# Transposes of the next batch's norm in a feed-forward phase: one chunk behind each of four blocks, in place of four chunks behind one

## What was changed

`norm_t_` gets a chunk number. The schedule calls it for chunk 0 behind `down` in block 8, for chunk 1 in block 9, chunk 2 in block 10 and chunk 3 in block 11, where it was called once, for all four, in block 10. The waits for the norm, for the scale and bias and for the split of the batch before are made with chunk 0. The wait for the PSUM bank stays with each chunk. The instructions themselves, and their number, stay the same. ScalarE's copies move in the same way, as it walks the same schedule. The first batch's norm is still transposed in one place.

```diff
@@ -1534,15 +1534,16 @@
                         down(b, f - mlag)
                     if after and f == 6:
                         norm_in(b + 1)
-                    if after and f == 10:
-                        norm_t_(b + 1)
+                    if after and 0 <= f - mlag - 5 < KC:
+                        norm_t_(b + 1, f - mlag - 5)
                 if after:
                     norm_split(b + 1)
                 for f in range(NF - mlag, NF):
                     down(b, f)
                 finish(b)
             weights(0, KC)
-            norm_t_(0)
+            for ch in range(KC):
+                norm_t_(0, ch)
             norm_split(0)
             entry(0, True, True)
             with eng.Fori(1, B - 1) as b:
@@ -1609,13 +1610,13 @@
                 if first == 0:
                     act.wait_ge(b_in, 32)
 
-            def norm_t_(b):
-                act.wait_ge(nm.mod_done.sem, nm.mod_done.at(b, 1))
-                act.wait_ge(nm.low.sem, nm.low.at(b, 0))
-                for ch in range(KC):
-                    act.wait_ge(norm_t.sem, norm_t.at(b, ch + 1))
-                    act.activation(full[:, ch, :], norm_ps[ch % 2][:, :], ACT.Identity, bias=bf["mod"][:, 1, ch, :],
-                                   scale=bf["mod"][:, 0, ch, :]).then_inc(full_done.sem, 1)
+            def norm_t_(b, ch):
+                if ch == 0:
+                    act.wait_ge(nm.mod_done.sem, nm.mod_done.at(b, 1))
+                    act.wait_ge(nm.low.sem, nm.low.at(b, 0))
+                act.wait_ge(norm_t.sem, norm_t.at(b, ch + 1))
+                act.activation(full[:, ch, :], norm_ps[ch % 2][:, :], ACT.Identity, bias=bf["mod"][:, 1, ch, :],
+                               scale=bf["mod"][:, 0, ch, :]).then_inc(full_done.sem, 1)
 
             def up(b, f):
                 act.wait_ge(hidden.sem, hidden.at(b, f + 1))
@@ -1670,13 +1671,13 @@
             for q in (norm_t, hidden, summed):
                 pe.sem_inc(q.sem, q.credit)
 
-            def norm_t_(b):
-                pe.wait_ge(nm.normed.sem, nm.normed.at(b, TT))
-                for ch in range(KC):
-                    pe.wait_ge(full_done.sem, full_done.at(b, ch - 1))
-                    for t in range(TT):
-                        last = pe.transpose(norm_ps[ch % 2][:, t * P:(t + 1) * P], bf["x"][:, t, ch * P:(ch + 1) * P], k.ident[:, :])
-                    last.then_inc(norm_t.sem, 1)
+            def norm_t_(b, ch):
+                if ch == 0:
+                    pe.wait_ge(nm.normed.sem, nm.normed.at(b, TT))
+                pe.wait_ge(full_done.sem, full_done.at(b, ch - 1))
+                for t in range(TT):
+                    last = pe.transpose(norm_ps[ch % 2][:, t * P:(t + 1) * P], bf["x"][:, t, ch * P:(ch + 1) * P], k.ident[:, :])
+                last.then_inc(norm_t.sem, 1)
 
             def up(b, f):
                 if is_first(b) and f % KC == 0:
```

## The program it belongs to

```python
xm = _ln(x, norm2_w) * (1 + sc_mlp) + sh_mlp            # per batch: 512 tokens x 512
h = jax.nn.gelu(xm @ mlp_W1 + mlp_b1, approximate=True)  # 512 x 2048
mlp_out = h @ mlp_W2 + mlp_b2                            # 512 x 512
return x + g_mlp * mlp_out
```

## The kernel as it stood

| what | before |
|---|---|
| median of 3 runs | 2710.27 us (2707.38 to 2710.29) |
| profiled execution, its own time | 2709.89 us |
| profiled execution, span | 2708.2 us |
| PE busy (TensorE matmuls and transposes) | 2485.3 us, 92% |
| DVE busy (VectorE) | 1555.7 us, 57% |
| ACT busy (ScalarE) | 1262.4 us, 47% |
| POOL busy (GpSimd) | 999.8 us, 37% |
| granted TensorE clock over the span | 0.96 of full speed |
| first and last transpose of the feed-forward (L1678) | start at 1956.0 and 2569.7 us |

### Profiler output for the unedited kernel

The page is one execution under the profiler, slowest core; times in us unless marked ns, Lnnn a source line. Parts: engine busy times, 40 slices in busy tenths (PEclk is TensorE's granted clock), DMA queues, the critical chain, the costliest instruction groups (busy, mean ns, idle before and its releaser), DMA issues. The chain is left out here.

```text
span 2708.2 us, 45389 instructions
## 1 busy us (share of the span) xinstructions
PE 2485.3 (92%) x13712; PEld 1858.5 (69%) x13712; DVE 1555.7 (57%) x4076; ACT 1262.4 (47%) x2712; POOL 999.8 (37%) x1234
## 2 busy tenths in 40 slices
PE   7789999768999999999998699999699999999997
PEld 4367676456776767767675467776478888888886
DVE  3168787556666566666665377777455424442442
ACT  1155555248687777868777345454241111111110
POOL 0024444336666566665665224444301101110111
PEclk9889999979999999999999889999899999999999
DMA  9511221243232332323232212212232001100100
GB/s 274 147 64 57 79 76 57 76 132 93 77 86 73 95 98 62 106 67 93 71 93 79 67 56 69 97 66 85 73 115 78 20 31 50 51 19 32 50 35 16
DMA packets 129476, 207.43 MB, mean 77 GB/s; under 512 B 39902, under 2 KB 40671, under 8 KB 129263
## 3 DMA queue, kind: packets, MB, share of 16 engines
q1 hardware_dynamic: 119023, 171.36, 22.0%
q0 software_dynamic: 10240, 33.56, 3.3%
HBM read 115.87 MB, written 38.65 MB: 57 GB/s over the span
## 5 line engine op out<-in xcount | busy, mean ns | idle before, releaser
L1374 DVE CUSTOM_DVE_ANT_0 s_scores<-s_ps_score,s_mask_add 128x512 f32<-128x512 f32 x512 | 334.3, 687 | 276.6 <-PE s_ps_score L1443 273.0
L1258 POOL TENSOR_SCALAR s_probs<-s_probs,s_inv 128x512 f32<-128x512 f32 x512 | 348.4, 693 | 310.6 <-DVE s_inv L1381 309.2
L1301 ACT ACTIVATE s_probs<-s_scores,s_low_score 128x512 f32<-128x512 f32 x512 | 366.1, 717 | 83.0 <-DVE s_low_score L1374 64.2
L1623 ACT ACTIVATE m_hid<-m_ps_hid,m_b 128x512 f32<-128x512 f32 x128 | 88.3, 690 | 572.8 <-PE m_ps_hid L104 535.5
L1310 ACT COPY s_probs_t<-s_ps_turn 128x512 f32<-128x512 f32 x512 | 271.5, 581 | 138.6 <-PE s_ps_turn L1453 138.6
L798 POOL TENSOR_TENSOR x_probs<-x_probs,x_inv 128x308 f32<-128x308 f32 x256 | 194.7, 764 | 328.1 <-DVE x_inv L906 326.5
L1453 PEld LDWEIGHTS s_ps_turn<-ident,s_probs 128*128 128x128 f32 x2048 | 236.1, 143 | 109.2 <-issue 58.0
L1453 PE MATMUL s_ps_turn<-ident,s_probs 128*128 128x128 f32 x2048 | 275.7, 279 | 37.3 <-ACT s_probs_t L1310 37.3
L850 ACT ACTIVATE x_probs<-x_scores 128x308 f32<-128x308 f32 x256 | 118.0, 461 | 333.3 <-DVE x_scores L916 332.2
L1651 DVE CAST m_hh<-m_hid 128x512 fp32r<-128x512 f32 x128 | 54.3, 424 | 371.9 <-ACT m_hid L1623 371.9
L1595 POOL TENSOR_TENSOR m_res<-m_res,m_gated 128x512 f32<-128x512 f32 x32 | 41.4, 1295 | 486.0 <-DVE m_gated L1664 485.4
(11 more groups left out here) (165 smaller groups left out, 5356.1 us busy)
## 6 DMA issues: line engine op xcount, KB each, us to landing
s_stack<-s_high_part SPq DMA_DIRECT2D x512, 64.0 KB, 2.0
x_after_cross<-x_res POOLq DMA_DIRECT2D x64, 256.0 KB, 2.3
norm_x<-x_after_cross SPq DMA_DIRECT2D x16, 1024.0 KB, 8.0
s_stack<-s_with_cos SPq DMA_DIRECT2D x256, 64.0 KB, 2.0
p_w<-L_xcond_adaLN_W SPq DMA_DIRECT2D x9, 1024.0 KB, 14.5
norm_x<-x SPq DMA_DIRECT2D x8, 1024.0 KB, 5.4
x_res<-x SPq DMA_DIRECT2D x8, 1024.0 KB, 5.1
s_res<-x_after_cross SPq DMA_DIRECT2D x8, 1024.0 KB, 6.8
```

The lines of the kernel that those rows point to most:

```text
L1258: pool.tensor_scalar(tile, tile, inv[:, n % PR:n % PR + 1], 0.0, ALU.mult, ALU.add).then_inc(probs_done.sem, 1)
L1301: act.activation(probs[:, n % PR, :], scores[:, n % 2, :], ACT.Exp, bias=low_score[:, n % PR:n % PR + 1], scale=-1.0, accum_out=sums[:, n ...
L1374: dve.tensor_tensor_reduce(scores[:, n % 2, :], score_ps[n % 2][:, :], mask_add[:, 2 * half + n % 2, :], 1.0, BIG, ALU.add, ALU.min, low_s ...
```

## Forecast, written ahead of the run

TensorE was taken to bound the feed-forward. Per batch, 0.80 us of waits less 0.42 us of restarts saves 0.38 us, or 0.80; over seven batches 2.7 to 5.6, about 3.8 us off 2710.27: 2706.5 us, range 2702.5 to 2710.5.

## On the chip

The kernel needs nearly the same time, 0.19% less.

| what | before | after |
|---|---|---|
| median of 12 runs each | 2707.39 us | 2702.12 us (2698.05 to 2709.79) |
| ratio | | 0.9981, 95% interval 0.9972 to 0.9990 |
| profiled execution, its own time | 2709.89 us | 2709.79 us |
| profiled execution, span | 2708.2 us | 2708.0 us |
| first to last GELU of the feed-forward, profiled execution | 707.78 us | 702.35 us |

The kernel is 5.27 us faster, 0.19%. The spans of the two profiled executions hardly differ, because the phases ahead, which are the same in both, took longer in the profile of after: its first feed-forward transpose starts at 1960.9 us, against 1956.0 us. From that transpose to the end of the span it is 747.1 us after and 752.2 us before, 5.1 us less.

What follows compares the result with a forecast made beforehand.

Steps and rivals of the forecast that it cites:

- The main cause: Feed-forward transposes: waits for ScalarE to empty two PSUM banks cost 0.80 us per batch; spreading the chunks removes both.
- the restart: Matmuls behind the feed-forward transposes restart slowly, 0.14 us; paid four times instead of once, adding 0.42 us per batch.
- The size of the waits: Feed-forward transposes: 0.80 us per batch waiting for ScalarE, 0.43 us ahead of the third chunk, the rest ahead of the fourth.
- the upper of the two savings: Feed-forward: 0.80 us per batch, 5.6 us over seven batches, if the restart follows a wait and not a switch.
- The middle, 3.8 us: Whole kernel: saving taken from a range of 2.7 to 5.6 us over seven batches.
- The norm in time: First chunk moves from 2386.22 to about 2375.3 us; its norm ends at 2370.0, so no new wait.
- The strongest way to be slower: TensorE drains at each matmul/transpose change: four groups cost 3.58 us against 2.68, kernel 2716.6 us; over 0.2% slower: chance 0.07.

## Review

### Why the prediction was wrong in its size and right in its cause

**The outcome.** The kernel took 2702.12 us against 2707.39 us, 5.27 us or 0.19% less (ratio 0.9981, interval 0.9972 to 0.9990). The forecast was 2706.5 us, 3.8 us less than the 2710.27 us it started from, within 2702.5 to 2710.5 us. The time lies 0.4 us below that range. Of the miss of 4.4 us, 2.9 us is the start: twelve runs put the kernel before at 2707.39 us where three had put it at 2710.27 us. The other 1.5 us is a term of the sum. Either alone would have left the time inside the range: it took both. The forecast gave a gain within 0.2% a chance of 0.71 and a larger one 0.22. The 0.19% lies within, but its interval, 0.10% to 0.28%, reaches into both.

**The main cause, forecast rightly.** In one place, TensorE had to wait for ScalarE to empty one of two PSUM banks, twice per batch; with 5.4 us of matmuls between two chunks, both waits are gone. The cost of the transposes on TensorE, read as what they add to the 5.44 us between two GELUs, fell from 2.68 to 1.88 us per batch, 5.6 us over seven batches, and the feed-forward became 5.43 us shorter in the traces. That the waits did it, and not the spreading, was shown from both sides. With all sixteen transposes left in one place, but the third chunk in a third bank, a batch cost 2.00 us, and the stage was 4.8 us shorter in the trace (the median of the whole kernel only 1.8 us, with an interval from 0.5 to 6 us). With all chunks in one bank, so that there were three whole waits, a batch cost at least 5.04 us, and the kernel took 2736.81 us. The Trainium skill states this on the page Perfetto Trace Analysis, section Matmuls: independent groups should rotate through different PSUM banks, so that one is emptied while the next is filled. The traces agree, and add that two banks are too few when four chunks of 0.44 us each follow one another and a copy takes 0.78 us.

**The step that failed: the restart, charged at every switch.** The forecast took 0.14 us of slow restart behind the transposes, paid four times in place of once, and so took 3 x 0.14 = 0.42 us per batch back. Measured, three more places took back 0.09 to 0.10 us: the four places cost 1.88 us per batch, and the one place without its waits 2.68 - 0.89 = 1.79 us before (the 0.89 is worked out in the next paragraph), and 2.00 - 0.22 = 1.78 us with a third bank, where 0.16 us of wait and 0.06 us of slow start behind it remained. The slow restart is there at each place: with four transposes a place costs 0.47 us, of which 0.36 us run from the first transpose to the first matmul, so 0.11 us is lost behind it, most of it because the second matmul follows after 0.31 us instead of 0.227 us. But the first matmul starts 0.03 us after the last transpose, where the next transpose would have come after 0.109 us. That gives 0.08 us back at each place, and the forecast left it out. With eight transposes in each of two places the cost of a place was 0.91 us, with four it is 0.47, with two in each of eight places 0.27. Less 0.109 us for each transpose, 0.03 to 0.06 us is left for the switch.

**The size of the waits was off as well, by the same amount.** The forecast's 0.80 us for the waits came from 2.54 - 16 x 0.109, which counts a full 0.109 us for the last transpose, though the matmul follows it after 0.03 us. The waits cost 0.89 us: 0.59 us ahead of the third chunk (0.43 idle, and 0.16 in which the pipeline drained) and 0.30 us behind that (0.18 us of wait ahead of the fourth chunk, and 0.06 us for each of the two chunks, whose second transpose comes late behind a wait). 0.89 less three more switches at 0.03 us is 0.80 us, which is what was saved. So the upper of the two savings that the forecast gave, 0.80 us per batch and 5.6 us in all, was the measured one. That it agrees so closely is luck, as the 0.09 us missing from the waits and the 0.09 us for the switches cancel. The middle, 3.8 us, was drawn down by a restart counted without what a switch gives back.

**The norm in time, rightly.** The forecast held that the first chunk, moved ahead by two blocks, would still find its norm ready. The norm ends 5.3 us before its first transpose. No new wait appears anywhere in TensorE's waits over the stage.

**The drain at each switch, feared and absent.** The strongest way to be slower, in the forecast, was that TensorE loses 0.16 us going in and 0.16 us coming out of each group. Going in, the first transpose starts 0.23 us behind the last matmul, the ordinary spacing; coming out, the matmul starts 0.03 us behind the last transpose, which itself takes 0.27 us.

### What to carry to other kernels

When short bursts on the busiest engine go through two PSUM banks, compare the burst's length per bank (here 0.44 us) with the copy's (0.78 us). Where the copy is longer, the third burst waits, and other work between the bursts removes that wait whole; a third bank saved nearly as much in the trace, 0.68 of the 0.80 us per batch. The price of going back and forth is to be read as the spacing of a regular event with and without the burst, since a late second matmul or an early first one, looked at alone, misleads. And the list of waits gives a lower bound: it showed 0.44 us per batch where 0.80 us was to be had, as it leaves out the drain of the pipeline, the slow start behind a wait and short waits inside a run of equal instructions. Gains of this size need many runs: the third-bank kernel, 4.8 us shorter in its stage, was only 1.8 us faster by the medians.

### What the runs showed of the hardware that was not expected

TensorE's clock fell behind quite short pauses. With all four chunks in one bank, the transposes ran with three pauses of 0.87 us between 2215.2 and 2220 us, in all 2.39 us busy out of 5. Then the matmuls behind them came 0.41 to 0.43 us apart instead of 0.227, from 2220.4 to 2223.8 us. Timeline of TensorE in such a batch:

```profile
2219.68 0.66 PE L1678 MATMUL m_ps_norm<-ident,norm_x 128*128 128x128 f32 x4 [0.87 <-ACT m_full L1617]
2220.09 0.50 PE L104 MATMUL m_ps_hid<-m_xh,m_w1h 128*128 128x512 f32 x1
2220.41 0.61 PE L104 MATMUL m_ps_hid<-m_xl,m_w1h 128*128 128x512 f32 x1
2220.82 0.63 PE L104 MATMUL m_ps_hid<-m_xh,m_w1l 128*128 128x512 f32 x1
2221.24 0.63 PE L104 MATMUL m_ps_hid<-m_xh,m_w1h 128*128 128x512 f32 x1
...
2223.80 0.41 PE L104 MATMUL m_ps_hid<-m_xh,m_w1h 128*128 128x512 f32 x1
2224.05 0.39 PE L104 MATMUL m_ps_hid<-m_xl,m_w1h 128*128 128x512 f32 x1
```

The same stretches by window: busy us (instructions) of PE, PEld, DVE, ACT and POOL, then the granted clock, the DMA share and GB/s.

```profile
2215.00:2220.00 5.00, 2.39 (x17) 1.59 (x16) 0.00 (x0) 2.33 (x3) 0.00 (x0) 1.00 0.00 0
2220.40:2223.40 3.00, 3.00 (x9) 2.34 (x8) 0.00 (x0) 0.76 (x1) 0.00 (x0) 0.50 0.00 0
2223.80:2226.00 2.20, 2.20 (x11) 1.80 (x10) 0.53 (x2) 0.69 (x1) 0.00 (x0) 0.99 0.00 0
```

The granted clock was 1.00 (2.4 GHz) during the pauses, 0.50 (1.2 GHz) behind them and then 0.99, the upper level again, at a cost of 1.6 us (12.08 against 10.49 us of spacing). In four of the seven batches the same pauses brought no fall: in one of them the granted clock was 1.00 from 2125.2 to 2128.0 us, and 1.00 from 2125 to 2140 us. The Trainium skill's page TensorE: Matmul & The Clock Gate, section A second HAM failure mode: psum-queue depth-cycling, tells of a kernel that cycles through PSUM banks, in which short idle times between groups of matmuls are frequent enough for the clock to go up and down between its two levels, at a cost between the bursts. The rows above agree, with no single pause over 0.87 us. In the kernel before, with 0.43 us idle per batch, and in the change the granted clock was 1.00 from 2100 to 2500 us, and the spacings with transposes in all seven batches were 8.12 to 8.19 us before and 5.90 to 5.92 us after. So the clock has no part in what the transposes cost in either.
